# Attention heads scored two steps ahead of their weighted sums in a post-norm transformer layer

### Which function is being tuned?

```python
q = rms_norm(x @ Wq + bq, gq);  k = rms_norm(x @ Wk + bk, gk);  v = x @ Wv + bv
attn = softmax(einsum("bhqd,bhkd->bhqk", q, k) / sqrt(128))
out = einsum("bhqk,bhkd->bhqd", attn, v) @ Wo + bo
x = layernorm(x + out)
gate = x @ gate_w.T + lora;  up = x @ up_w.T + lora
x = layernorm(x + (silu(gate) * up) @ down_w.T + lora)
```

### What does the change do?

Step h now scores head h + 2 before it sums head h, and the values of the next pair are computed after the sum instead of before it. On VectorE and ScalarE a step opens with the second half (chunks 2 and 3) of head h + 1's pieces, interleaved with the scores of head h + 2, and ends with the first half of head h + 2's pieces. The key and query splits move to step h for head h + 3, both in the middle of ScalarE's step. The split of the value weights moves to the start of the even step, on VectorE and on GpSimd, where it stands among the maxima. Before the loop, head 1 is scored and its first half made. The last steps and the order of the DMA issues follow.

```diff
@@ GpSimd @@
-                for part in range(2):
-                    wv_low(use0(b, "attend") + 1, part)
-                with pool.Fori(0, PAIRS - 1) as p:
-                    for e in range(2):
-                        hh = 2 * p + e
-                        pool.wait_ge(s_done, TC * (h0 + hh + 1))
-                        k_low(h0 + hh + 2, e)
-                        for c in range(TC):
-                            neg_maxima(h0 + hh + 1, 1 - e, c)
-                    for part in range(2):
-                        wv_low(use0(b, "attend") + p + 2, part)
+                def step(hh, e, use=None, more=True):
+                    for c in range(TC):
+                        if use is not None and c < 2:
+                            wv_low(use, c)
+                        neg_maxima(h0 + hh + 2, e, c)
+                    if more:
+                        k_low(h0 + hh + 3, 1 - e)
+                with pool.Fori(0, PAIRS - 2) as p:
+                    step(2 * p, 0, use0(b, "attend") + p + 1)
+                    step(2 * p + 1, 1)
@@ ScalarE @@
+                def next_qk(hh, e, pair):
+                    act.wait_ge(s_done, TC * (h0 + hh - 1))
+                    qk_high(hh, e, 0, pair)
+                    qk_high(hh, e, 1, pair)
...
                     if e == 0:
                         v_high(pair, 1)
...
-                    exps(h + 1, 1 - e, 0)
+                    p_high(h + 1, 1 - e, 2)
+                    p_high(h + 1, 1 - e, 3)
+                    if more:
+                        exps(h + 2, e, 0)
...
-                    exps(h + 1, 1 - e, 1)
-                    if not last:
-                        qk_high(hh + 2, e, 1, pair + 1)
-                    p_high(h + 1, 1 - e, 0)
-                    exps(h + 1, 1 - e, 2)
-                    p_high(h + 1, 1 - e, 1)
-                    exps(h + 1, 1 - e, 3)
+                    if more:
+                        exps(h + 2, e, 1)
+                    if next_heads:
+                        next_qk(hh + 3, 1 - e, pair + 1 + e)
+                    if more:
+                        exps(h + 2, e, 2)
+                        p_high(h + 2, e, 0)
+                        exps(h + 2, e, 3)
...
-                    if next_k:
-                        act.wait_ge(s_done, TC * (h + 2))
-                        qk_high(hh + 3, 1 - e, 0, pair + 1 + e)
-                    if e and not last:
+                    if e and more:
                         act.wait_ge(pT_used, TC * h + 4)
                         v_high(pair + 1, 0)
-                    p_high(h + 1, 1 - e, 2)
-                    p_high(h + 1, 1 - e, 3)
+                    if more:
+                        p_high(h + 2, e, 1)
                     store_o(h, e, hh)
@@ VectorE @@
-                    for c in range(TC):
-                        scale_scores(h + 1, 1 - e, c)
+                    if use is not None:
+                        next_wv(use, pair)
+                    if more:
+                        scale_scores(h + 2, e, 0)
                     if e == 0:
                         v_low(pair, 1)
...
-                    invert_sums(h + 1, 1 - e, 0)
-                    if not last:
-                        q_low(h + 2, hh + 2, e)
-                    p_low(h + 1, 1 - e, 0)
-                    p_low(h + 1, 1 - e, 1)
-                    if use is not None:
-                        next_wv(use, pair + 1)
+                    p_low(h + 1, 1 - e, 2)
+                    if more:
+                        scale_scores(h + 2, e, 1)
+                    p_low(h + 1, 1 - e, 3)
...
+                    if more:
+                        scale_scores(h + 2, e, 2)
+                        scale_scores(h + 2, e, 3)
+                    if next_q:
+                        q_low(h + 3, hh + 3, 1 - e)
+                    if more:
+                        invert_sums(h + 2, e, 0)
+                        p_low(h + 2, e, 0)
...
-                    invert_sums(h + 1, 1 - e, 1)
-                    if e:
+                    if e and more:
                         v_low(pair + 1, 0)
-                    p_low(h + 1, 1 - e, 2)
-                    p_low(h + 1, 1 - e, 3)
+                    if more:
+                        p_low(h + 2, e, 1)
+                        invert_sums(h + 2, e, 1)
@@ TensorE @@
+                for c in range(TC):
+                    scores(h0 + 1, 1, c)
                 values(1, 0)
                 values(1, 1)
...
-                    if not (last and e):
+                    if more:
                         for c in range(TC):
-                            scores(h + 1, 1 - e, c)
-                    for work in fillers:
-                        work()
+                            scores(h + 2, e, c)
                     for j in range(TC):
                         if e == 0 and j % 2 == 0:
                             pe.wait_ge(v_ready, 2 * pair + j // 2 + 1)
                         weighted(h, pair, e, j)
+                    for work in fillers:
+                        work()
```

More of the change, by code:

```diff
@@ L532, in _ @@
                     sp.wait_ge(xT_ready, KC)
-                    for half in range(2):
-                        transpose_p(h0, 0, half)
                 for e in range(2):
@@ L541, in _, with next_qk, step_loads @@
                         load_w(0, use0(b, "attend") + 1, wv_v[:, :, W2:2 * W2])
-                if b == 0:
-                    for half in range(2):
-                        transpose_p(h0, 0, half)
-                def pair_loads(p):
[L547 to L559, removed]
+                def next_qk(hh, e):
+                    sp.wait_ge(k_ready, h0 + hh - 1)
+                    load_k(b, hh, e)
+                    sp.wait_ge(q_ready, h0 + hh - 1)
+                    load_q(b, hh, e)
+                transpose_p(h0, 0, 0)
+                next_qk(4, 0)
+                transpose_p(h0, 0, 1)
+                transpose_p(h0 + 1, 1, 0)
+                def step_loads(hh, e, p=None, more=True):
+                    transpose_p(h0 + hh + 1, 1 - e, 1)
+                    if p is not None:
+                        load_w(0, use0(b, "attend") + 2 + p, wv_v[:, :, bass.ds(p * W2 + 2 * W2, W2)])
+                    if more:
+                        next_qk(hh + 5, 1 - e)
+                    transpose_p(h0 + hh + 2, e, 0)
+                def pair_loads(p):
+                    step_loads(2 * p, 0, p)
+                    step_loads(2 * p + 1, 1)
                 if b:
@@ L565, in _ @@
                         sp.dma_start(x1_dram[c * P:(c + 1) * P, :], res_a[:, c, :]).then_inc(x1_out[0], 16)
-                with sp.Fori(2 * b, PAIRS - 2) as p:
+                with sp.Fori(2 * b, PAIRS - 3) as p:
                     pair_loads(p)
+                step_loads(HEADS - 6, 0, PAIRS - 3)
+                step_loads(HEADS - 5, 1, None, False)
+                transpose_p(h0 + HEADS - 3, 1, 1)
                 load_wo(b, 0)
-                for hh in (HEADS - 3, HEADS - 2, HEADS - 1):
-                    for half in range(2):
-                        transpose_p(h0 + hh, hh % 2, half)
+                transpose_p(h0 + HEADS - 2, 0, 0)
+                transpose_p(h0 + HEADS - 2, 0, 1)
+                transpose_p(h0 + HEADS - 1, 1, 0)
+                transpose_p(h0 + HEADS - 1, 1, 1)
                 load_wo(b, 1)
@@ L693, in _ @@
                         neg_maxima(0, 0, c)
-                for part in range(2):
-                    wv_low(use0(b, "attend") + 1, part)
-                with pool.Fori(0, PAIRS - 1) as p:
-                    for e in range(2):
-                        hh = 2 * p + e
-                        pool.wait_ge(s_done, TC * (h0 + hh + 1))
-                        k_low(h0 + hh + 2, e)
-                        for c in range(TC):
-                            neg_maxima(h0 + hh + 1, 1 - e, c)
-                    for part in range(2):
-                        wv_low(use0(b, "attend") + p + 2, part)
-                for c in range(TC):
-                    neg_maxima(h0 + HEADS - 1, 1, c)
+                k_low(h0 + 2, 0)
+                for c in range(TC):
+                    neg_maxima(h0 + 1, 1, c)
+                def step(hh, e, use=None, more=True):
[8 more added lines that the diff above has]
+                    step(2 * p + 1, 1)
+                step(HEADS - 4, 0, use0(b, "attend") + PAIRS - 1)
+                step(HEADS - 3, 1, None, False)
+                for part in range(2):
+                    wv_low(use0(b, "merge"), part)
                 for e in range(2):
@@ L1007, in _, with head_step @@
                         ln_root(act, 0, c)
-                for c in range(TC):
-                    p_high(h0, 0, c)
+                if b:
+                    exp_table()
+                def next_qk(hh, e, pair):
+                    act.wait_ge(s_done, TC * (h0 + hh - 1))
+                    qk_high(hh, e, 0, pair)
+                    qk_high(hh, e, 1, pair)
+                p_high(h0, 0, 0)
+                p_high(h0, 0, 1)
```

(130 more changed lines are left out.)

2 lines of the change are left out of this document (removed).

### Where does the old version spend its time?

How to read it: one execution, slowest core, us unless ns; L and a number is a source line. 1 busy time by engine, 2 the same in 40 slices (tenths; PEclk the granted TensorE clock), 3 DMA queues, 4 the chain that set the end, 5 groups by cost and what they waited for, 6 DMA issues and landing times.

```text
span 1414.7 us, 22376 instructions
## 1 busy us (share of the span) xinstructions
PE 1274.1 (90%) x6134; PEld 992.8 (70%) x6134; DVE 1046.5 (74%) x2305; ACT 917.4 (65%) x1717; POOL 294.8 (21%) x444
## 2 busy tenths in 40 slices
PE   9999999998888889887898688888898789999998
PEld 7888888886665666565687456655665568888886
DVE  7888888887888888887466688888888566554324
ACT  6877877777778778776354677787787444332222
POOL 0000000002332333331200323323333110122212
PEclk9999999999999999898999899999998899999999
DMA  5666665556778778775521687788787543412002
GB/s 190 217 204 205 222 207 194 181 187 168 176 161 186 177 164 184 175 158 122 198 86 48 162 202 180 162 186 178 163 185 171 142 119 117 162 36 65 12 0 90
DMA packets 371142, 217.22 MB, mean 154 GB/s; under 512 B 275264, under 2 KB 322064, under 8 KB 371104
## 3 DMA queue, kind: packets, MB, share of 16 engines
q1 hardware_dynamic: 370496, 215.19, 58.7%
q0 software_dynamic: 320, 1.05, 0.2%
q10 hardware_dynamic: 288, 0.52, 0.1%
HBM read 111.86 MB, written 37.75 MB: 106 GB/s over the span
## 4 chain that ended last, share of the span: by engine, by line
PE 49%; issue 31%; POOL 12%; DVE 4%; ACT 1%; DMA 1%; POOLq 1%; SPq 0%; DVEq 0%; ACTq 0%
PE bank L1745 9%; PE bank L1746 9%; PE bank L1747 9%; PE bank L1802 7%; PE bank L1804 7%; PE bank L1803 7%; POOL qk_lo L665 6%; POOL w_lo L682 3%; POOL neg_max L677 3%; DMA xraw<-xT 1%; POOLq L676 1%; DVE pieces L1500 0%; DVE xc_lo L1274 0%; PE bank L1767 0%; ACT slots L963 0%
## 5 line engine op out<-in xcount | busy, mean ns | idle before, releaser
L1500 DVE SCALAR_TENSOR_TENSOR pieces<-slots,inv_sum,pieces 128x512 f16<-128x512 f32 x256 | 227.5, 909 | 74.8 <-ACT pieces L972 69.6
L963 ACT ACTIVATE slots<-slots,neg_max,rq 128x512 f32<-128x512 f32 x256 | 205.6, 804 | 87.0 <-POOL neg_max L677 87.0
L972 ACT ACTIVATE pieces<-slots,inv_sum 128x512 f16<-128x512 f32 x256 | 176.2, 713 | 51.3 <-DVE inv_sum L1494 51.3
L665 POOL TENSOR_TENSOR qk_lo<-kbuf,qk_hi 128x512 fp32r<-128x512 f32 x64 | 95.3, 1490 | 508.9 <-ACT qk_hi L833 504.9
L1483 DVE CUSTOM_DVE_ANT_0 slots<-bank,rk_rows 128x512 f32<-128x512 f32 x256 | 166.1, 682 | 3.7 <-issue 3.0
L1917 PE MATMUL bank<-w_hi,xT_hi 128*128 128x256 f32 x512 | 130.4, 287 | 16.1 <-DVE w_hi L1168 15.3
L1745 PE MATMUL bank<-pT_even,v_hi 128*128 128x512 f16 x128 | 63.9, 500 | 75.4 <-DMA pT_even<-pieces 75.4
L1918 PE MATMUL bank<-w_hi,xT_lo 128*128 128x256 f32 x512 | 130.3, 286 | 0.0
L1802 PE MATMUL bank<-xc_hi,ws_hi 128*128 128x512 f32 x310 | 121.7, 393 | 0.9 <-ACT c_out L805 0.9
L1803 PE MATMUL bank<-xc_lo,ws_hi 128*128 128x512 f32 x310 | 120.7, 389 | 0.0
L1804 PE MATMUL bank<-xc_hi,ws_lo 128*128 128x512 f32 x310 | 120.6, 389 | 0.0
(11 more groups left out here) (229 smaller groups left out, 3244.9 us busy)
## 6 DMA issues: line engine op xcount, KB each, us to landing
kq_scratch<-c_out SPq DMA_DIRECT2D x128, 256.0 KB, 2.6
w_stage<-wv SPq DMA_DIRECT2D x48, 512.0 KB, 4.5
kbuf<-kq_scratch SPq DMA_DIRECT2D x64, 256.0 KB, 3.7
qbuf<-kq_scratch SPq DMA_DIRECT2D x64, 256.0 KB, 3.3
w_stage<-wo SPq DMA_DIRECT2D x32, 512.0 KB, 3.6
ws_stage<-wq SPq DMA_DIRECT2D x16, 512.0 KB, 4.4
ws_stage<-wk SPq DMA_DIRECT2D x15, 512.0 KB, 3.9
gu_stage<-gate_w SPq DMA_DIRECT2D x5, 512.0 KB, 4.2
```

Source lines behind the costliest of these rows:

```text
L665: nc.gpsimd.tensor_tensor(qk_lo[e][:, 1, :], kbuf[:, e, :], f(qk_hi[e][:, 1, :]), ALU.subtract)\
L963: nc.scalar.activation(slots[:, s, :], slots[:, s, :], ACT.Exp, bias=neg_max[:, s:s + 1], scale=rq[:, TC * of + c:TC * of + c + 1], accum_ ...
L972: nc.scalar.activation(pieces[e][:, c, 0:S], slots[:, s, :], ACT.Copy, scale=inv_sum[:, s:s + 1])\
L1500: nc.vector.scalar_tensor_tensor(pieces[e][:, c, S:2 * S], slots[:, s, :], inv_sum[:, s:s + 1], pieces[e][:, c, 0:S], ALU.mult, ALU.subtra ...
```

### What were the times without the change?

| | |
|---|---|
| time, median of 3 | 1413.48 us |
| the profiled execution's own time | 1416.54 us |
| its span | 1414.7 us |
| TensorE matmul busy | 1274.1 us, 90% |
| VectorE busy | 1046.5 us, 74% |
| ScalarE busy | 917.4 us, 65% |
| GpSimd busy | 294.8 us, 21% |
| first and last weighted sum of an even head start | 341.3 us, 1120.5 us |

### Faster or slower?

The edit cost 2.3% of the run time.

The kernel after the change takes 1446.55 us (median of 4, 1445.72 to 1447.48) against 1413.53 us for the kernel before it on the same chip, a ratio of 1.0234 with a 95% interval of 1.0216 to 1.0252. The profiled execution of after has a span of 1445.6 us, against 1414.7.

What follows compares the result with a forecast made beforehand. The prediction took the VectorE–ScalarE exchange as the bound: added links make a pair about 21 us instead of 20, +30 us over some 30 steady pairs, less a little for shorter ends; forecast 1440 us, range 1385 to 1468.

Steps and rivals of the forecast that it cites:

- TensorE isn't the bound: Attention stage: TensorE waits 75.4 us for transposed pieces of even heads, off the path; removing that gives nothing by itself.
- the exchange between VectorE and ScalarE: Attention stage: sets the 20 us of a pair, VectorE busy 17.59, ScalarE 15.56, the rest waits on each other.
- The prediction's chain: One step's operations on VectorE and ScalarE, from inverse to inverse: 8.3 us, about 10.1 with inverses, maxima and hand-overs.
- while the third exponential runs (0.80): Link of a step: the query's low part on VectorE runs during ScalarE's third exponential, 0.80 us, before a high piece.
- The second link: Start of a step: low piece 2 (0.91 us) comes before the scaling of chunk 1 (0.68 us).
- third link: Middle of a step: both key and query splits, about 1.3 us, stand between an exponential and the query's low part.
- a pair then takes about 21 us instead of 20: Attention stage: the added links lengthen a pair to about 21 us; over some 30 steady pairs, +30 us.
- The odd step: Step without the weight split: chain of 8.3 us plus about 1.8, an estimate, gives 10.1 us.
- the even step: Step with the weight split and the values' low part ahead of low piece 2: about 10.8 us.
- a little less for shorter ends: Ends of the attention stage: a small unsized deduction from the +30 us.
- The way to the other side: Attention stage: interleaving hides ScalarE's latency, about 18.5 us a pair, 30 times 1.5 us saved, 1368 us; faster: chance 0.33.

### Why was the prediction right, and where it was off?

**That TensorE isn't the bound, and that removing its wait gives nothing: right.** The prediction read from the kernel before that VectorE hardly ever waits for scores (3.7 us in all), so that TensorE's 75.4 us of waits for transposed pieces lay off the path. These waits fell to 8.5 us (TensorE now waits for split queries and values instead), and the kernel became slower. No run removed the wait alone, but the work was tested: with a third of the products of scores and weighted sums left out, 65.4 us of TensorE's busy time, the changed kernel took 1444.9 instead of 1446.6 us.

**That the exchange between VectorE and ScalarE sets a pair's length, and that the change adds links to it: right, and this is the main cause.** Both engines run their lists in order, and each score chunk crosses between them several times, so an operation put ahead of a crossing delays it although its engine is free at another time. The change added two such places, both in VectorE's list. First, the inverse of the first two row sums now stands behind the next query's low part, which itself waits for ScalarE: put back ahead of it, and nothing else altered, the changed kernel took 1391.9 us, 54.6 us less. Second, the scaling of chunk 1 stands behind the values' low part and low piece 2, so that ScalarE is idle for 2.19 us before the second exponential: with the scalings of chunks 0 and 1 together, the changed kernel took 1415.1 us, 31.4 us less. With both it took 1332.5 us, 5.7% under the kernel before (interval 5.4 to 5.9%). The two places thus cost more than the whole loss of 33 us; what remains of the change is a gain that they hid. Which part of it gives that gain (the earlier scores, the high pieces at the head of the step, the order of the splits) no run isolated.

**The links, one by one: the larger one was not seen as such.** The prediction's chain had the query's low part "while the third exponential runs (0.80)", as if nothing but that exponential stood before the high piece. The trace shows that the high piece waits 0.88 us beyond it, for the inverse. In the kernel before the query's low part took 0.75 us, less than the exponential; after the change GpSimd makes the key's low part beside it and it takes 1.14, which no term of the prediction had. The second link, low piece 2 ahead of the scaling of chunk 1, was in the chain. Its third link, the key split that now stands ahead of the third exponential (0.61 us on ScalarE), was not run by itself.

**The size: the time was nearly met (1440 against 1446.55 us), by luck: errors that cancel.** The step that was mis-sized is "a pair then takes about 21 us instead of 20". A pair took 21.0 us before the change, not 20, and 22.8 after: +1.8, not +1. The odd step was put at 10.1 us and took 10.4, the even step at 10.8 and took 12.4. Low piece 2 was taken at its mean of 0.91 us and takes 1.84 there, beside GpSimd's split of the value weights, and that split also stands ahead of the first maximum. Against this, "a little less for shorter ends" was 12.4 us: +43.3 us over 28 pair intervals became +30.9 us in the span.

**The way to the other side, 1368 us by interleaving that hides ScalarE's latency: did not come in this order, but was no fantasy.** The rival needed 18.5 us a pair. With the two places in VectorE's list mended, a pair took 18.83 us.

**What fell on the way.** GpSimd's split of the value weights looked like a part of the loss, since cutting it to 8 columns brought the changed kernel back to 1414.8 us. The same cut brought the kernel before the change from 1412.6 to 1362.4 us. It is a cost of both kernels and no cause of the difference. And moving this split to the odd step, into an apparent gap of VectorE, made the changed kernel slower still, 1476.2 us.

**What stays open.** The rest of the difference between the edges of the stages in the two kernels (12.4 us in favour of the change) was read from the traces and not isolated. The change also laid work of GpSimd and VectorE side by side that had been apart: the query's low part rose from a mean of 0.77 to 1.16 us, the bias of a maximum from 0.20 to 0.36. Both stretches lie inside the two waits named above (0.39 of 0.88 us, 0.44 of 2.19); no run took them away alone, so how much of the two places' cost is order and how much is this collision stays open.

### What carries over to other kernels?

When two in-order engines pass the same data back and forth, price a reordering by walking one step of the exchange across both lists, and ask for every short instruction that releases the other engine (here an inverse of 128x2 elements) whether something that itself waits stands ahead of it. Put such a release as early as its input allows, ahead of longer work that is ready later. A total that comes back to the old value after an edit doesn't prove that the edit was the whole cause: compare the length of the steady period too, since gains at the edges can hide a second loss.

### What did the runs show of the hardware?

GpSimd and VectorE lengthen each other's instructions here, in both directions, by up to about the length of the other's instruction. GpSimd's timeline in the even step of the kernel after the change (line 689 makes the low part of the value weights, 684 the bias of a maximum):

```profile
524.62 1.38 POOL L689 TENSOR_TENSOR w_lo<-w_stage,w_hi 128x512 fp32r<-128x512 f32 x1 [5.51 <-DVE w_hi L1188]
525.96 0.19 POOL L684 TENSOR_TENSOR neg_max<-row_max,neg_rq 128x1 f32<-128x1 f32 x1
526.10 1.27 POOL L689 TENSOR_TENSOR w_lo<-w_stage,w_hi 128x512 fp32r<-128x512 f32 x1
528.61 0.63 POOL L684 TENSOR_TENSOR neg_max<-row_max,neg_rq 128x1 f32<-128x1 f32 x1 [1.25 <-DVE row_max L1503]
```

Low piece 2 starts at 526.07, beside the second split, and takes 1.84 us instead of 0.75. The bias of a maximum takes 0.19 us, but 0.63 where a low piece of VectorE runs beside it (528.46 to 529.20): it ends at 529.24, just behind that piece. Its mean rose from 196 to 357 ns with the change. The scaling (524.79, 0.69 us) and the values' low part (525.40, 0.75 us), which read one of their operands from PSUM, ran beside the first split at their usual lengths.

The Trainium skill, page SBUF — State Buffer, section "Who interferes with whom", says that a VectorE instruction with two SBUF inputs contends with a GpSimd instruction that reads SBUF, and that with at most one SBUF input, outside the two-port modes, it doesn't. The trace agrees on both: 1.84 against 0.75 us for the low piece, no stretch for the scaling and the values' low part. A short instruction with one SBUF input was stretched too: in the kernel before, the inverse's 128x2 multiplication took 1.25 us instead of 0.15 beside the low part of the weights. Whether it ran in a two-port mode no run here shows.

What was not expected was the price: the low half of one weight slab a pair, 2.65 us on GpSimd, was worth 50.2 us in the kernel before, and a pair fell from 20.98 to 19.32 us when it was cut.
